# Joining the stages on both sides of a two-layer graph network's gathers, and replacing one carry gather by one-hot products

### What is the reference?

```python
x = x + gat(layernorm(x))        # x_l = x@W_l+b_l, x_r = x@W_r+b_r; logits = leaky_relu(x_l[src]+x_r[dst])·att, 4 heads
                                 # softmax over the edges of a dst and a self loop; out = segment_sum(alpha*x_l[src]) + bias
x = x + moe0(layernorm(x))       # shared MLP 256-256-128-256 plus top 2 of 4 expert MLPs 256-128-64-256, gates = softmax(x@gW+gb)
def max_layer(x):                # on the layernorm of x
    xp  = relu(x @ W_proj.T + b_proj)
    agg = segment_max(xp[src], dst)              # edges and self loops
    out = relu(agg @ W_l.T + b_l + x @ W_r.T)
    return (out - mean(out,0)) * rsqrt(var(out,0) + 1e-5) * gamma + beta      # batch norm over the nodes
x = x + max_layer(layernorm(x))
x = x + moe1(layernorm(x))       # shared MLP of 1024 plus top 2 of 8 experts, gates = softmax(x@Wr)
```

### Which lines change?

The ten blocks between the attention loop and the routing are rebuilt as six (the carry and the max gathers stay blocks of their own), with Python loops written out in place of most hardware loops. The carry block now also loads each node's own rows and computes the self-loop logits; the attention bias is folded into the projection's biases. The merge and the first gate become one block, with VectorE, TensorE and ScalarE working on two neighbouring groups; `idx_end` and `idx_carry` are used as indices directly, and the end rows of three groups are gathered in the carry block. The first mixture and the projection become one block: projection tiles of group g - 1 are put between the products of group g. In the block of the max gathers TensorE makes one-hot tiles and the whole product with W_r. The combine stage has one gather per tile; the carry row of each node comes from products of one-hot tiles with the carry rows split in two parts, and the batch-norm statistics are taken group by group. Applying the batch norm, turning back, adding and the second gate are one block.

Merge and first gate, TensorE and VectorE orders, and the self-loop logits in the carry block:

```diff
+                v(nc.vector.tensor_scalar(att8[:, :], att_b[:, :], 1.0 - SLOPE, None, ALU.mult))
+                def self_logits(g):
+                    b, w = g % 2, slice(g * TU, (g + 1) * TU)
+                    dve.wait_ge(s_ol[b], 16 * (g // 2 + 1))
+                    dve.wait_ge(s_or[b], 16 * (g // 2 + 1))
+                    nc.vector.tensor_tensor(orr[:, b], orr[:, b], ol[:, b, :, 0:F], ALU.add).then_inc(s_sz, 1)
+                    dve.wait_ge(s_sz, g + 1)
+                    nc.vector.scalar_tensor_tensor(out=orr[:, b], in0=orr[:, b], scalar=0.0,
+                                                   in1=att8[:, :].unsqueeze(1).broadcast_to([P, TU, F]),
+                                                   op0=ALU.max, op1=ALU.mult).then_inc(s_sq, 1)
+                    dve.wait_ge(s_sq, g + 1)
+                    step(nc.vector.tensor_reduce(self_l[:, w, :], orr[:, b].rearrange("p t (h c) -> p t h c", h=H), AX.X, ALU.add))
+                    nc.vector.tensor_tensor(self_l[:, w, :], self_l[:, w, :], ol[:, b, :, F:XW], ALU.add).then_inc(s_sl, 1)
...
+                total_(0)
+                pe.wait_ge(loaded, total["gate0"])
+                for g in range(1, NG):
+                    total_(g)
+                    gates(g - 1)
+                gates(NG - 1)
...
+                exponents(0)
+                weights(0)
+                for g in range(NG):
+                    if g + 1 < NG:
+                        exponents(g + 1)
+                        weights(g + 1)
+                    added(g)
+                    variance(g)
+                    if g:
+                        take(g - 1)
+                    normalize(g)
+                take(NG - 1)
```

First mixture and projection, the order that all engines follow (A, B, C: the three layers; X, Y: a projection tile and the last one's end):

```diff
+            XP_SLOTS = {2: (0, 1, 2), 3: (3, 4), 4: (5, 6)}
+
+            def schedule():
+
+                for u in a_units[0]:
+                    yield "A", 0, u
+                for u in a_units[1]:
+                    yield "A", 1, u
+                for hf in HALVES:
+                    yield "B", 0, hf
+                for m in range(NM_):
+                    fill = []
+                    if m + 2 < NM_:
+                        fill += [("A", m + 2, u) for u in a_units[(m + 2) % NN]]
+                    if m + 1 < NM_:
+                        fill += [("B", m + 1, hf) for hf in HALVES]
+                    g, n = divmod(m, NN)
+                    tiles = [(g - 1) * TU + j for j in XP_SLOTS.get(n, ())] if g else []
+                    fill += [("X", t, None) for t in tiles]
+                    for i in range(max(NPR, len(fill))):
+                        if i < len(fill):
+                            yield fill[i]
+                        if i < NPR:
+                            yield "C", m, i
+                    if tiles:
+                        yield "Y", tiles[-1], None
+                for j in range(TU):
+                    yield "X", (NG - 1) * TU + j, None
+                yield "Y", NT - 1, None
```

Block of the max gathers, what TensorE does beside them:

```diff
+                for n, w in enumerate(quads):
+                    if n >= 2:
+                        pe.wait_ge(s_hot, n - 1)
+                    for t in range(w.start, w.stop):
+                        m = nc.tensor.matmul(cb[n % 2][:, t - w.start, :], mrf[:, t:t + 1].broadcast_to([P, P]), ident[:, :],
+                                             start=True, stop=True)
+                    m.then_inc(s_mrb, 1)
...
+                for n in range(NHG):
+                    if n >= 2:
+                        pe.wait_ge(s_rx, n - 1)
+                    for o in range(KF):
+                        for k in range(KF):
+                            m = nc.tensor.matmul(rb[n % 2][:, o, 0:GW], wt[:, 1, k, o * P:(o + 1) * P],
+                                                 XT[:, k, n * GW:(n + 1) * GW], start=(k == 0), stop=(k == KF - 1))
+                    m.then_inc(s_rp, 1)
```

Combine stage: GpSimd's gathers before and after, TensorE, VectorE:

```diff
-                    for j in range(TU):
-                        for buf, ix, tab in ((ge, ie, max_tab), (gc, ic, max_carry)):
-                            pool.indirect_dma_start(buf[:, b, j, :], None, tab,
-                                                    bass.IndirectOffsetOnAxis(ix[:, b, j:j + 1], 0)).then_inc(s_sg[b], 16)
...
+                    if g >= NM and j == 0:
+                        pool.wait_ge(s_at, (g - NM + 1) * TU)
+                        alone(pool)
+                    pool.indirect_dma_start(ge[:, g % NM, j, :], None, max_tab,
+                                            bass.IndirectOffsetOnAxis(max_end[:, t:t + 1], 0)).then_inc(s_sg[g % NM], 16)
 
             @block.tensor
+                def carry(g):
+                    if g:
+                        pe.wait_ge(s_ag, g)
+                    for j in range(TU):
+                        for n in range(2):
+                            m = nc.tensor.matmul(cp[:, j, :], hot[:, g * TU + j, :], crow[:, n, :], start=(n == 0 and j % 2 == 0),
+                                                 stop=(n == 1 and (j % 2 == 1 or j == TU - 1)))
+                    m.then_inc(s_cp, 1)
...
+                carry(0)
+                for g in range(NG):
+                    for t in range(g * TU, (g + 1) * TU):
+                        turn(t)
+                    if g + 1 < NG:
+                        carry(g + 1)
+                    products(g)
...
+                for g in range(NG):
+                    b = g % NM
+                    dve.wait_ge(s_ow[g % 2], 16 * (g // 2 + 1))
+                    dve.wait_ge(s_sg[b], 16 * TU * (g // NM + 1))
+                    nc.vector.tensor_tensor(ge[:, b], ge[:, b], ox[:, g % 2], ALU.max).then_inc(s_om, 1)
+                    dve.wait_ge(s_om, g + 1)
+                    dve.wait_ge(s_cp, g + 1)
+                    nc.vector.tensor_tensor(ge[:, b], ge[:, b], cp[:, :, :], ALU.max).then_inc(s_ag, 1)
+                    if g:
+                        add(g - 1)
+                        stats(g - 1)
+                add(NG - 1)
+                stats(NG - 1)
```

Batch norm and second gate, TensorE's order and VectorE's:

```diff
+                back(0)
+                for g in range(1, NG):
+                    back(g)
+                    gates(g - 1)
+                gates(NG - 1)
...
+                for g in range(NG):
+                    added(g)
+                    variance(g)
+                    if g:
+                        take(g - 1)
+                    normalize(g)
+                take(NG - 1)
```

More of the change, by code:

```diff
@@ new lines, in graph_block_kernel @@
+        own_l = xl_tab.rearrange("(t p) f -> p t f", p=P)
+        own_r = xr_tab.rearrange("(t p) f -> p t f", p=P)
+        NM = 3
+        s_ol, s_or = ([sem_(f"own_{n}_rows_landed{b}") for b in range(2)] for n in ("left", "right"))
+        s_ge, s_gc = [sem_(f"end_rows_landed{b}") for b in range(NM)], [sem_(f"run_rows_of_nodes_landed{b}") for b in range(2)]
+        s_sz, s_sq, s_sl = sem_("self_z_ready"), sem_("self_relu_att_ready"), sem_("self_logits_ready")
+        mc = ExitStack()
+        ge, gc = sb("ge", [P, NM, TU, SW], c=mc), sb("gc", [P, 2, TU, SW], c=mc)
@@ L1040, in _ @@
                 nc.gpsimd.memset(X[:, NT - 1, :], 0.0).then_inc(s_tail, 1)
+                for g in range(NM):
+                    end_rows(pool, g)
             @block.tensor
@@ L1092, in _ @@
                     v(nc.vector.tensor_scalar(same[:, k, :], lr[0:NQ, :], lasts[:, k:k + 1], None, ALU.is_equal))
+                for g in range(SELF_FIRST):
+                    self_logits(g)
                 dve.wait_ge(s_cm, 1)
@@ L1104, in _ @@
                 nc.vector.tensor_tensor(num, num, back[:, 0].unsqueeze(3).broadcast_to([NQ, KQ, H, C]), ALU.mult).then_inc(s_cw, 1)
+                for g in range(SELF_FIRST, NG):
+                    self_logits(g)
+                dve.wait_ge(s_sl, NG)
                 total["v"] = v.n
@@ L1239, in trip @@
[L1239 to L1246 removed]
+                    nc.vector.tensor_tensor(X[:, w, :], X[:, w, :], sump[:, :, :], ALU.add).then_inc(s_xadd, 1)
+                    dve.wait_ge(s_xadd, g + 1)
+                    for t in range(g * TU, (g + 1) * TU):
+                        v(nc.vector.bn_stats(st6[:, t, :], X[:, t, :]))
@@ new lines, in take, with normalize @@
+                def take(g):
+                    dve.wait_ge(s_gm, (g + 1) * TU)
+                    nc.vector.tensor_tensor(gate[:, g * TU:(g + 1) * TU, 0:4],
+                                            mm_ps[g % 2][:, 0:4 * TU].rearrange("p (t n) -> p t n", n=4),
+                                            gb[:, :].unsqueeze(1).broadcast_to([P, TU, 4]), ALU.add).then_inc(s_gu, 1)
+                def normalize(g):
+                    w = slice(g * TU, (g + 1) * TU)
+                    dve.wait_ge(s_gd, g + 1)
+                    step(nc.vector.reciprocal(rstd[:, w], tmp[:, w]))
+                    for t in range(g * TU, (g + 1) * TU):
+                        if g and t % TU == 0:
+                            dve.wait_ge(s_gt, g * TU)
+                        nc.vector.tensor_scalar(xn[:, t % TU, :], X[:, t, :], mean[:, t:t + 1], rstd[:, t:t + 1],
```

(136 more changed lines are left out.)

999 lines of the change are left out of this document (554 added, 445 removed).

### What did one profiled run look like?

The page is one execution under the profiler, slowest core; times in us unless marked ns, Lnnn a source line. Parts: engine busy times, 40 slices in busy tenths (PEclk is TensorE's granted clock), DMA queues, the critical chain, the costliest instruction groups (busy, mean ns, idle before and its releaser), DMA issues. The chain is left out here.

```text
span 4588.3 us, 68770 instructions
## 1 busy us (share of the span) xinstructions
PE 3017.3 (66%) x14965; PEld 2166.8 (47%) x14966; DVE 2837.4 (62%) x5013; ACT 1412.0 (31%) x3833; POOL 2331.9 (51%) x2672
## 2 busy tenths in 40 slices
PE   4789999999974579985000000000749889999988
PEld 2345555555542265553000000000737579999966
DVE  5889999999974742326444444443143338888843
ACT  1523333333320032222000000000343148888841
POOL 1377777777745500000777777775700643333354
PEclk8989999999986768988555555555866999999999
DMA  4767777777764400002666666665412248887753
GB/s 127 257 192 232 233 233 234 233 233 234 233 207 129 116 6 0 0 0 68 206 203 206 213 206 206 212 206 169 124 43 113 75 153 237 236 237 237 237 158 105
DMA packets 542423, 774.29 MB, mean 169 GB/s; under 512 B 66644, under 2 KB 439661, under 8 KB 542363
## 3 DMA queue, kind: packets, MB, share of 16 engines
q1 hardware_dynamic: 437003, 472.20, 31.8%
q0 software_dynamic: 105360, 301.40, 22.2%
HBM read 486.33 MB, written 287.05 MB: 169 GB/s over the span
## 5 line engine op out<-in xcount | busy, mean ns | idle before, releaser
L830 POOL DMA_INDIRECT xl<-xl_tab,gather_index x832 | 822.8, 989 | 263.2 <-issue 204.9
L1566 POOL DMA_INDIRECT mb<-xp_tab,max_gather_index x784 | 749.8, 956 | 240.5 <-issue 220.5
L1609 PE MATMUL ft<-ident,last_max 128*128 128x128 f32 x2 | 0.7, 431 | 1006.4 <-PEq L1535 1006.4
L800 PE MATMUL segment_sum<-xl,same 128*128 128x260 f32 x1664 | 469.0, 405 | 28.3 <-ACT state L868 10.8
L1609 PEld LDWEIGHTS ft<-ident,last_max 128*128 128x128 f32 x2 | 0.3, 206 | 1006.8 <-issue 1006.8
L768 PE MATMUL zp<-xl,ident 128*128 128x512 f32 x832 | 439.6, 610 | 18.4 <-DVE q L917 10.2
L2224 PE MATMUL eh<-xt,ew_split 128*128 128x256 f32 x2736 | 397.5, 281 | 8.0 <-DVE xt L2300 8.0
L2338 POOL CAST ew_split<-ew_raw 128x256 fp32r<-128x256 f32 x458 | 211.1, 461 | 373.4 <-DVE ew_split L2296 226.4
L2209 PE MATMUL ey<-ew_split,eh_split 128*128 128x256 f32 x2736 | 394.5, 280 | 0.2 <-DVE eh_split L2314 0.2
L771 PE MATMUL zp<-xr_hi,onehot 128*128 x832 | 385.0, 484 | 0.0
L1588 DVE SCALAR_TENSOR_TENSOR mb<-mb,keep 128x256 f32<-128x256 f32 x672 | 326.6, 486 | 90.2
(11 more groups left out here) (435 smaller groups left out, 6454.9 us busy)
## 6 DMA issues: line engine op xcount, KB each, us to landing
soft_tab<-state SPq DMA_DIRECT2D x208, 528.0 KB
max_tab<-mb SPq DMA_DIRECT2D x112, 896.0 KB
ew_raw<-in_L_ffn_W1p SPq DMA_DIRECT2D x228, 256.0 KB, 4.9
ew_raw<-in_L_ffn_W2p SPq DMA_DIRECT2D x114, 256.0 KB, 5.0
ew_raw<-in_L_ffn_W2p SPq DMA_DIRECT2D x57, 512.0 KB, 6.3
dlb<-dl_tab SPq DMA_DIRECT2D x104, 256.0 KB, 3.4
slot_x<-slot_zeros SPq DMA_DIRECT2D x19, 768.0 KB, 19.8
xs<-slot_x SPq DMA_DIRECT2D x57, 256.0 KB, 3.8
```

Source lines behind the costliest of these rows:

```text
L800: nc.tensor.matmul(ob[t % 2][:, 0:XW], same[:, t, :], xl[:, k, t, :], start=True, stop=True).then_inc(s_o, 1)
L830: pool.indirect_dma_start(xl[:, k, t, :], None, xl_tab, bass.IndirectOffsetOnAxis(ix[:, k, t:t + 1], 0)).then_inc(s_row[k][t // HS], 16)
L1566: pool.indirect_dma_start(mb[:, b, t, :], None, xp_tab, bass.IndirectOffsetOnAxis(ix[:, b, t:t + 1], 0)).then_inc(s_mrow[b], 16)
```

### What were the times without the change?

| what | before |
|---|---|
| time, median of three runs | 4588.51 us |
| profiled execution, its own time | 4589.98 us |
| span in the trace | 4588.3 us |
| busy TensorE / VectorE / ScalarE / GpSimd | 3017.3 / 2837.4 / 1412.0 / 2331.9 us |
| granted TensorE clock, mean over the span | 0.811 |
| granted clock while the max gathers run (2170 to 3090 us) | 0.50 |

### What was expected?

No single engine was taken to be busy throughout the joined stages; the max gathers, about 1,000 us, stay. Gains of 57, 80, 95 and 20 us sum to 252 us, so 4336 us, range 4260 to 4430.

### Did it help?

Faster: a run takes 5.3% less time than it did.

| what | before | after |
|---|---|---|
| time, median of four runs | 4588.62 us (4587.76 to 4595.93) | 4344.67 us (4340.58 to 4348.01) |
| ratio, with its 95% interval | | 0.9465 (0.9448 to 0.9481) |
| span in the trace | 4588.3 us | 4340.6 us |
| busy TensorE / VectorE / ScalarE / GpSimd | 3017.3 / 2837.4 / 1412.0 / 2331.9 us | 2989.1 / 2846.3 / 1354.3 / 2250.4 us |
| granted clock, mean | 0.811 | 0.837 |

What follows compares the result with a forecast made beforehand.

Steps and rivals of the forecast that it cites:

- Merge and first gate: Two stretches of 238 us before, joined at some 170 us; about 57 us back after the carry block's 10 us stretch.
- the carry in front: Carry block ahead of the merge: takes the self-loop logits, where VectorE mostly waits; larger loads stretch it by 10 us.
- the 170 us for the joined stage: Merge joined with first gate: groups overlap, but TensorE's middling clock and alternation with VectorE keep it at some 170 us.
- First mixture and projection: 488 us before; joined, bound by TensorE at some 385 us plus a 25 us tail for the last projection: 80 us less.
- Combine: End of loop to end of batch-norm statistics: 202 us before, 107 expected, W_r products moved under the max gathers: 95 less.
- paced by 98 gathers: In the combine, 98 gathers of over 1 us set the pace; the 49 carry gathers cost 51 us and 15 us.
- Batch norm and second gate: 55 us of applying and adding, then a gate of some 82 us; handing back and forth stays: 20 us less.
- The rival: TensorE stays at 1.2 GHz in the joined mixture, other gains halved: kernel ends near 4750 us; no separate chance given.

### Why was the prediction right, and where its terms were not?

The main cause of the 244 us is that the stages around the max gathers, in which each engine waited for another, now wait less, above all in three places. The first gate runs beside the merge (put behind it, the stage became 70 us longer and the ratio 0.9616 instead of 0.9465). The W_r products left the combine for the 1,000 us in which TensorE idled (put back, the combine grew by 48.5 us). And the first mixture no longer stops at the end of each group: it became 63 us shorter, with or without the projection among its products. The first two were put back one at a time; of the third a run shows the size, and the traces show where it stood. The forecast of 4336 us was within 9 us of the 4344.67, but that closeness is in part luck: the terms were off by up to 27 us each, two gains larger than forecast, two smaller and one cost higher, and made up for each other. Its readings of its own rows are off by 1 to 2 us in places (238 less 170 and 10 is 58 and not 57, 488 less 385 and 25 is 78 and not 80, applying and adding took 57 us and not 55), which changes nothing.

**Merge and first gate: 67 us expected, 93.8 measured; the carry in front: 10 expected, 24.2 measured.** The term that was mis-sized is the 170 us for the joined stage, put there because of TensorE "at a middling clock and the alternation with VectorE". It took 150.7 us. With the gate put behind the merge, the merge by itself took 136 us, so the gate stands almost wholly beside it. (6.5 us more come from the bounds: the forecast counted 238 us before, the stage as cut here had 244.5.) The carry's stretch by "the larger loads" was put at 10 us and came to 24.2: own rows and node rows make the block move 249 GB/s on average, against 161 before. VectorE waiting there, in the changed kernel:

```profile
1398.28 2.02 DVE L1161 TENSOR_TENSOR orr<-orr,ol 128x1792 f32<-128x1792 f32 x1 [14.37 <-DMA orr<-xr_tab]
...
1414.63 2.03 DVE L1161 TENSOR_TENSOR orr<-orr,ol 128x1792 f32<-128x1792 f32 x1 [9.99 <-DMA orr<-xr_tab]
```

With the rows of five groups not loaded, and the same VectorE passes, the block took 79.1 us instead of 105.5. The self-loop passes themselves are hidden, as forecast. But what left the merge paid little by itself: the merge alone became some 26 us shorter (136 us in place of 162), and the carry block 24.2 longer.

**First mixture and projection: 80 us expected, 66.1 measured.** The prediction made TensorE the bound of the joined stage, at 385 us and a tail. TensorE was busy 383.6 of the stage's 419.3 us, so that step held in the main; the wrong one is that joining gives the gain, the projection filling TensorE's gaps. With all projection tiles behind the mixture, the mixture alone took 323 us instead of 386, and TensorE was busy 317 of them: no gaps were left to fill. The projection then adds 96 us when joined and took 99 as a stage of its own. TensorE, joined, turns a projection tile, waits for ScalarE's copy and makes the product, and only then turns the next:

```profile
1814.36 0.38 PE L1591 MATMUL xp_turned<-ident,xnxp 128*128 128x128 f32 x2
1815.21 1.13 PE L1598 MATMUL xp_product<-wproj_t,XT 128*128 128x256 f32 x4 [0.47 <-ACT XT L1663]
1816.18 0.38 PE L1591 MATMUL xp_turned<-ident,xnxp 128*128 128x128 f32 x2
```

A tile takes 1.83 us of TensorE's time, the same as in the tail with nothing beside it; these waits for the copy add up to 22.0 us of the stage. In the kernel before, where two tiles took turns, seven went by in 10.7 us (2111.1 to 2121.7), 1.53 each. What made the mixture shorter shows in the traces: at the end of each group TensorE waited 1.45 and 3.09 us for VectorE to take the last outputs, 31.8 us in all, against 2.7 us in the changed mixture with the projection behind it; and after these waits the granted clock was 0.50 and the products took up to twice as long, so that TensorE was busy 343 us in the mixture, now 317. No run put this stop back by itself. The second output buffer and the products between the outputs are needed in the new order: with TensorE made to wait as if there were one buffer, 33 us came back; with the outputs in a row, 13. The Trainium skill says (Perfetto Trace Analysis, section Matmuls) that independent groups of matmuls should rotate through PSUM banks, so that emptying one overlaps the products of the next. The 33 us agree.

**Combine: 95 us expected, 76.3 measured.** The prediction had the stage "paced by 98 gathers" and took 66 us of its 95 from the 49 carry gathers that go. That is the term that was mis-sized: with 42 gathers put back, the stage took 25.5 us more. The gathers do not set the new pace; three groups are fetched ahead and GpSimd waits for TensorE, in the changed kernel:

```profile
3097.76 0.94 POOL L1930 DMA_INDIRECT mge<-max_tab,max_end  x1 [6.74 <-PE agg_turned L1956]
```

VectorE and TensorE pass a half group back and forth through one PSUM tile, in which TensorE's products land (3.37 us of waiting for the second half, 1.0 for ScalarE, 1.2 to 1.6 for the carry products), so a group takes 15.3 us where seven gathers take 8.8. Both removals were needed: with the W_r products back the stage took 48.5 us more, at 22 us a group, the pace of before (21.8), although the gathers were halved; with the gathers back alone a group took 17. The prediction named the W_r products as a by-line; put back, they cost more. By the traces 22.3 of the 76.3 us lie ahead of the first maximum, 47.1 between the first group's and the last's, and 6.9 after it. The first part was not put back as a whole: the first maximum came 33.2 us after the stage's start before and 10.9 in the changed kernel, 11.0 with the W_r products back and 18.5 with the gathers. The Trainium skill (Perfetto Trace Analysis, section Optimization Strategy) says that the same gap, repeating on the engine that should be saturated, can mean that PSUM or SBUF is too small for the next tile. Here both halves of a group's products go through one PSUM tile in turn; a second one was not tried, so no run shows it.

**Batch norm and second gate: 20 us expected, 33.3 measured.** The gain was sought in the overlap. With the gate put behind, only 7 us came back; the rest is that applying, turning and adding, now one pass of wider instructions, shrank from 56.8 to 27.4 us. ScalarE applied the batch norm in 98 instructions of 128 columns, busy 40.8 us, and does so now in 14 of 896 columns, busy 14.5. Which part of the rewriting gave how much was not tried. In the joined stage each group waits 5.5 of its 13.6 us for the gate products of the group before it.

**The rival** was TensorE staying at 1.2 GHz in the joined mixture, which would have brought the kernel to some 4750 us. The granted clock there was 0.98, and 1.00 from 1660 to 1990 us, against 0.88 before; the same 1,293 recorded matmuls were busy for 384 us instead of 406. Stretches of the changed kernel:

```profile
1608.00:1660.00 52.00, 46.46 (x139) 25.51 (x140) 20.69 (x46) 17.04 (x28) 1.73 (x2) 0.92 0.03 8
1660.00:1715.00 55.00, 52.96 (x175) 29.61 (x173) 26.05 (x64) 18.69 (x32) 0.00 (x0) 1.00 0.02 7
...
1935.00:1990.00 55.00, 51.54 (x178) 30.04 (x177) 26.76 (x67) 16.23 (x30) 0.00 (x0) 1.00 0.04 13
1990.00:2028.00 38.00, 25.84 (x101) 17.32 (x99) 20.70 (x63) 5.70 (x14) 0.30 (x1) 0.87 0.14 46
```

### What carries over to other kernels?

Joining two stages paid here what one could hide of the other, no more: a gate of 82 us beside a merge bound by other engines cost 14 us, but a projection given to the engine that had no gaps left cost 96 us joined and 99 alone, and 22 of the 96 are waits inside its own tiles. Before crediting a join, count for each engine what of the guest stage it must still do, loads included, and look at how the host stage stops at its group ends; that gave as much here, 63 us. Where two engines pass a tile back and forth, each product moved out of that loop counts in full: the W_r products cost nothing beside the gathers, and 48.5 us inside the loop. And taking a part out of the new kernel does not tell what the old one lost: one output buffer cost the new order 33 us, while the old one's loss, 31.8 us of waits at group ends and slower products behind them, stood in its own trace.

### What did the runs show of the hardware?

The granted clock by stage was not what I had expected. In the changed kernel TensorE was busy 83.3 of 104.9 us in the joined second gate, at a granted clock of 0.52, which is the lower level nearly throughout, and 85.8 of 125.8 us in the combine, at 0.83. In the first gate put behind its merge it was busy 60.9 of 82.5 us, at 0.50. No run here tells apart what makes the difference.

In the first mixture of the kernel before, the granted clock was 1.00 inside a group. At the group's end TensorE waited 1.45 and 3.09 us; from 1740 to 1748 us, behind these waits, the clock was 0.50, and 14 matmuls that took 3.29 us inside the group took 6.34. In the changed kernel, where TensorE's waits for these outputs are 1.8 us in the whole stage, the clock was 1.00 from 1660 to 1990 us. No run tells apart which difference between the two kernels keeps it there.

The max gathers did not feel their new neighbours: TensorE's 218 recorded matmuls, VectorE's one-hot tiles and ScalarE's copies ran in the same block, and it took 1003.5 us against 1002.5.
